# GpSimd operand sums in ten small steps, waits by token half, and attention two query tiles behind

### What is the reference?

```python
# x (4, 2048, 2048) float32, heads of 32
xn = (x - mean) / sqrt(var + 1e-5)
q, k, v = relu(heads(xn @ Wq.T)), relu(heads(xn @ Wk.T)), heads(xn @ Wv.T)
vk  = einsum('bhen,bhdn->bhed', pad_ones(v), k)
out = einsum('bhed,bhdn->bhen', vk, q)
a   = (out[:, :, :-1] / (out[:, :, -1:] + 1e-15)).reshape(...) @ w_proj.T + b_proj
h   = square(relu(xn @ ternary(W_fc).T))          # hidden 8192
f   = (h * rsqrt(mean(h*h) + eps)) @ ternary(W_proj).T
y   = x + a + f
```

### What was edited?

GpSimd's sums of a piece, two bursts of eight and four operations in two units, become ten steps of one or two operations, two in each of five units, each placed after an addition of the squares' norm or after an issue of an accumulating transfer. ScalarE's four high halves of a piece are made two at a time, at the start of the fourth and the fifth unit. The first two down groups of a chunk wait for the squares of their own token half alone. The load of xn for the queries is issued after the last load of `xo`, where it was issued before it. The first query weight's split comes ahead of the last key and value tiles. The matmuls of the attention run two query tiles behind, with three buffers each for `qh` and `ql`.

```diff
@@ -139,8 +139,8 @@
     atl = at("atl", [16, OWN], BF16, F0 + 98304)
     dnh = at("dnh", [16, 128], BF16, F0 + 131072)
     dnl = at("dnl", [16, 128], BF16, F0 + 135168)
-    qh = [at(f"qh{i}", [512], BF16, F0 + 139264 + 1024 * i) for i in range(2)]
-    ql = [at(f"ql{i}", [512], BF16, F0 + 141312 + 1024 * i) for i in range(2)]
+    qh = [at(f"qh{i}", [512], BF16, F0 + 149504 + 1024 * i) for i in range(3)]
+    ql = [at(f"ql{i}", [512], BF16, F0 + 152576 + 1024 * i) for i in range(3)]
     rec = at("rec", [512], F32, F0 + 143360)
     att = [at(f"att{i}", [512], F32, F0 + 145408 + 2048 * i) for i in range(2)]
@@ -217,9 +217,7 @@
-    BGF = {34 + 5 * b: b for b in range(16)}
-    BGH = {35 + 5 * b: b for b in range(16)}
-    BGL = {36 + 5 * b: b for b in range(16)}
+    BG = {34 + 5 * b + i: (b, i) for b in range(16) for i in range(5)}
@@ -316,7 +314,7 @@
                 e.dma_start(out=xo[m % 3][:].rearrange("p k h t -> p (k h t)"),
                             in_=xop[blk, KV_X[n % 7], :, :, :, :].rearrange("p k h t -> p (k h t)")
                             ).then_inc(s_xl[m % 3], 16)
-                if m == 2 * NPROD - 2:
+                if m == 2 * NPROD - 1:
                     e.wait_ge(s_wop, 4 * NPROD)
                     for half in range(2):
@@ -379,30 +377,35 @@
                     e.dma_start(out=acc[o, th, :, :], in_=stg[k % 4][:],
                                 accum_op=ALU.add).then_inc(s_acc[k % 4], 16)
-            def sums(b):
+            def sums(b, i, h):
                 src = bgx[b % 2]
                 f0, f1, f2, f3 = bgf
-                e.wait_ge(s_bgx[b % 2], 16 * (b // 2 + 1))
-                if b >= 1:
-                    e.wait_ge(s_bgl, b)
-                for f, o in ((f0, 0), (f1, 2), (f2, 3), (f3, 1)):
+                if i < 2:
+                    if i == 0 and h == 0:
+                        e.wait_ge(s_bgx[b % 2], 16 * (b // 2 + 1))
+                        if b:
+                            e.wait_ge(s_bgl, b)
+                    f, o = ((f0, 0), (f1, 2), (f2, 3), (f3, 1))[2 * i + h]
                     e.tensor_tensor(f[:], src[:, o, 0, :], src[:, o, 1, :], ALU.add).then_inc(s_pl, 1)
-                e.wait_ge(s_pl, 12 * b + 4)
-                e.tensor_tensor(f2[:], f2[:], f1[:], ALU.add).then_inc(s_pl, 1)
-                e.tensor_tensor(f1[:], f0[:], f1[:], ALU.subtract).then_inc(s_pl, 1)
-                e.wait_ge(s_pl, 12 * b + 6)
-                e.tensor_tensor(f0[:], f2[:], f0[:], ALU.subtract).then_inc(s_pl, 1)
-                e.wait_ge(s_pl, 12 * b + 7)
-                e.tensor_tensor(f3[:], f3[:], f0[:], ALU.subtract).then_inc(s_pl, 1)
-
-            def sums_low(b):
-                e.wait_ge(s_bgh, b + 1)
-                for o, f in enumerate((bgf[2], bgf[0], bgf[1], bgf[3])):
-                    r = e.tensor_tensor(bgo[:, o, 1, :], f[:], bgo[:, o, 0, :], ALU.subtract)
-                    r.then_inc(s_pl, 1)
-                e.wait_ge(s_pl, 12 * b + 12)
-                e.engine_nop().then_inc(s_bgl, 1)
+                elif i == 2 and h == 0:
+                    e.wait_ge(s_pl, 12 * b + 4)
+                    e.tensor_tensor(f2[:], f2[:], f1[:], ALU.add).then_inc(s_pl, 1)
+                elif i == 2:
+                    e.tensor_tensor(f1[:], f0[:], f1[:], ALU.subtract).then_inc(s_pl, 1)
+                elif i == 3 and h == 0:
+                    e.wait_ge(s_pl, 12 * b + 6)
+                    e.tensor_tensor(f0[:], f2[:], f0[:], ALU.subtract).then_inc(s_pl, 1)
+                elif i == 3:
+                    e.wait_ge(s_pl, 12 * b + 7)
+                    e.tensor_tensor(f3[:], f3[:], f0[:], ALU.subtract).then_inc(s_pl, 1)
+                else:
+                    e.wait_ge(s_bgh, 2 * b + h + 1)
+                    for o, f in ((0, f2), (2, f1)) if h == 0 else ((1, f0), (3, f3)):
+                        e.tensor_tensor(bgo[:, o, 1, :], f[:], bgo[:, o, 0, :], ALU.subtract).then_inc(s_pl, 1)
+                    if h:
+                        e.wait_ge(s_pl, 12 * b + 12)
+                        e.engine_nop().then_inc(s_bgl, 1)
             def load_w(p, i):
@@ -420,16 +423,16 @@
             for u in range(NUNIT):
                 load_raw(u + 6)
                 if is_up(u):
-                    for n in up_groups(u):
+                    for h, n in enumerate(up_groups(u)):
                         if n >= 4:
                             add_q(n)
+                        if u in BG:
+                            sums(*BG[u], h)
                 else:
                     for k in range(4):
                         accumulate(32 * (u // 16) + 4 * (u % 16 - 8) + k)
-                if u in BGF:
-                    sums(BGF[u])
-                if u in BGL:
-                    sums_low(BGL[u])
+                        if u in BG and k < 2:
+                            sums(*BG[u], k)
                 if 120 <= u < 124:
                     e.wait_ge(s_up, len(UP))
@@ -497,8 +500,8 @@
                 w = trn[u % RT][:].rearrange("p (k t) -> p k t", k=8)
                 t = slice(512 * th, 512 * th + 512)
                 for j in range(8):
-                    if r32 == 0:
-                        e.wait_ge(s_lo, 16 * c + (2 * j + 2 if c else 16))
+                    if r32 < 2:
+                        e.wait_ge(s_lo, 16 * c + (2 * j + 1 + th if c else 15 + th))
                     lhs = w[:, j, 128 * (o % 2):128 * (o % 2) + 128]
                     e.matmul(pb[3 + k % 2][:], lhs, hh[:, j, t], start=(j == 0), stop=False)
                     r = e.matmul(pb[3 + k % 2][:], lhs, hl[:, j, t], start=False, stop=(j == 7))
@@ -596,9 +599,9 @@
                 if f >= 2:
                     e.wait_ge(s_at, f - 1)
                 for ps, ah, al in ((pb[3 + f % 2], bdh, bdl), (pb[5 + f % 2], dnh, dnl)):
-                    e.matmul(ps[:], ah[:, g, :], qh[f % 2][:], start=True, stop=False)
-                    e.matmul(ps[:], al[:, g, :], qh[f % 2][:], start=False, stop=False)
-                    r = e.matmul(ps[:], ah[:, g, :], ql[f % 2][:], start=False, stop=True)
+                    e.matmul(ps[:], ah[:, g, :], qh[f % 3][:], start=True, stop=False)
+                    e.matmul(ps[:], al[:, g, :], qh[f % 3][:], start=False, stop=False)
+                    r = e.matmul(ps[:], ah[:, g, :], ql[f % 3][:], start=False, stop=True)
                 r.then_inc(s_nd, 1)
             e.wait_ge(s_xq, 16 * 8)
@@ -614,13 +617,13 @@
                 if f < 3:
                     e.wait_ge(s_kve, NTT - 3 + f)
                 if f == 32:
-                    e.wait_ge(s_al, 30)
+                    e.wait_ge(s_al, 28)
                 for k in range(16):
-                    if f == 32 and k == 8:
-                        attend(31)
-                    if f in (32, 33) and k == 15:
-
-                        e.wait_ge(s_al, f - 1)
+                    if f == 32 and k in (3, 8):
+                        attend(30 if k == 3 else 31)
+                    if f in (32, 33) and k >= 14:
+
+                        e.wait_ge(s_al, f - 3 + 2 * (k - 14))
                     e.matmul(pb[f % 3][:], w[:, 0, k, :], xh[:, k, t], start=(k == 0), stop=False)
                     e.matmul(pb[f % 3][:], w[:, 1, k, :], xh[:, k, t], start=False, stop=False)
                     r = e.matmul(pb[f % 3][:], w[:, 0, k, :], xl[:, k, t], start=False, stop=(k == 15))
@@ -629,8 +632,8 @@
                     while done < len(CTILES):
                         vk(done)
                         done += 1
-                if 1 <= f < 32:
-                    attend(f - 1)
+                if 2 <= f < 32:
+                    attend(f - 2)
         @block.vector
...
@@ -893,13 +901,9 @@
                         prep_add(n + 1, j)
                 if idx == 0 and j == 5 and p:
                     heads_low(p - 1)
-            def w_low(o):
-                e.wait_ge(s_wqh, o + 1)
-                e.tensor_tensor(wqo[o % 2][:, 1, :, :], wqr[o % 2][:], wqo[o % 2][:, 0, :, :],
-                                ALU.subtract).then_inc(s_wqs, 1)
-
+                if tt == NTT - 2:
+                    w_low(0)
             kv_low(pend)
-            w_low(0)
             heads_low(3)
             e.drain()
@@ -930,14 +934,16 @@
             w_low(1)
             for f in range(32):
                 e.wait_ge(s_qh, f + 1)
-                e.scalar_tensor_tensor(ql[f % 2][:], pb[f % 3][:], 0.0, qh[f % 2][:],
+                e.scalar_tensor_tensor(ql[f % 3][:], pb[f % 3][:], 0.0, qh[f % 3][:],
                                        ALU.max, ALU.subtract).then_inc(s_qe, 1)
+                if f >= 3:
+                    att_low(f - 3)
                 if f >= 2:
-                    att_low(f - 2)
-                if f >= 1:
-                    attend(f - 1)
+                    attend(f - 2)
                 if f % 2 == 1 and f < 31:
                     w_low((f + 3) // 2)
+            att_low(29)
+            attend(30)
             att_low(30)
             attend(31)
```

(40 more changed lines are left out.)

### What did one profiled run look like?

The page is one execution under the profiler, slowest core; times in us unless marked ns, Lnnn a source line. Parts: engine busy times, 40 slices in busy tenths (PEclk is TensorE's granted clock), DMA queues, the critical chain, the costliest instruction groups (busy, mean ns, idle before and its releaser), DMA issues.

```text
span 3955.3 us, 48461 instructions; the slowest of 8 cores (3935.3 to 3955.3 us)
## 1 busy us (share of the span) xinstructions
PE 3796.2 (96%) x18116; PEld 1777.4 (45%) x18116; DVE 2315.3 (59%) x2444; ACT 876.8 (22%) x1459; POOL 756.1 (19%) x758
## 2 busy tenths in 40 slices
PE   3799999999999999999999999999999989999999
PEld 2344444444444444444444444444444434444444
DVE  5786877778687787867534335334334435665332
ACT  2332323223132232323211121111111111111000
POOL 0121223445445454452210000000000000000000
PEclk9899999999999999999999999999999999999999
DMA  4536285573746647373753423422422241112332
GB/s 101 152 77 158 38 136 104 99 120 62 132 84 103 122 75 123 87 113 64 178 119 128 149 107 119 157 109 107 154 110 99 86 139 54 43 43 93 128 129 77
DMA packets 135045, 422.91 MB, mean 107 GB/s; under 512 B 10784, under 2 KB 43552, under 8 KB 119456
## 3 DMA queue, kind: packets, MB, share of 16 engines
q0 software_dynamic: 60160, 201.35, 26.3%
q1 hardware_dynamic: 74656, 218.46, 16.7%
HBM read 377.82 MB, written 109.05 MB: 123 GB/s over the span
## 4 chain that ended last, share of the span: by engine, by line
PE 86%; DMA 5%; POOL 2%; DVE 2%; issue 1%; DVEq 1%; ACT 1%; SPq 1%; ACTq 0%; POOLq 0%
PE pb L486 11%; PE pb L487 11%; PE pb L582 10%; PE pb L583 10%; PE pb L584 9%; PE pb L503 8%; PE pb L504 8%; PE pb L624 6%; PE pb L625 6%; PE pb L626 6%; DMA acc<-stg 3%; DMA xop<-bnc 1%; PE pb L473 1%; SPq L325 1%; POOL bgo L402 1%
## 5 line engine op out<-in xcount | busy, mean ns | idle before, releaser
L503 PE MATMUL pb<-hh,trn 128*128 128x512 bf16 x2048 | 783.8, 383 | 44.3 <-ACT stg L1002 35.7
L504 PE MATMUL pb<-hl,trn 128*128 128x512 bf16 x2048 | 783.4, 383 | 0.0
L486 PE MATMUL pb<-xnh,trn 128*128 128x512 bf16 x2048 | 782.2, 382 | 1.2 <-DVE xnl L658 1.2
L487 PE MATMUL pb<-xnl,trn 128*128 128x512 bf16 x2048 | 781.4, 382 | 0.0
L582 PE MATMUL pb<-wo,xo 128*128 128x512 bf16 x1792 | 680.6, 380 | 9.3 <-DMA xo<-xop 6.1
L583 PE MATMUL pb<-wo,xo 128*128 128x512 bf16 x1792 | 680.6, 380 | 0.0
L584 PE MATMUL pb<-wo,xo 128*128 128x512 bf16 x1792 | 680.4, 380 | 0.0
L667 DVE TENSOR_REDUCE s<-raw 128x256 f32<-128x2048 bf16 (+1 forms) x128 | 470.1, 3672 | 118.8 <-DMA raw<-w1d 58.4
L503 PEld LDWEIGHTS pb<-hh,trn 128*128 128x128 bf16 x2048 | 201.9, 99 | 290.8 <-issue 61.0
L371 POOL TENSOR_TENSOR gs<-gs,qt 128x512 f32<-128x512 f32 x128 | 195.6, 1530 | 609.3 <-ACT qt L996 603.0
L487 PEld LDWEIGHTS pb<-xnl,trn 128*128 128x128 bf16 x2048 | 201.6, 98 | 241.2 <-issue 5.5
(11 more groups left out here) (118 smaller groups left out, 4587.2 us busy)
## 6 DMA issues: line engine op xcount, KB each, us to landing
xo<-xop SPq DMA_DIRECT2D x56, 2048.0 KB, 7.8
acc<-stg POOLq DMA_DIRECT2D x256, 256.0 KB, 6.4
raw<-w1d POOLq DMA_DIRECT2D x64, 512.0 KB, 9.1
raw<-w2d POOLq DMA_DIRECT2D x64, 512.0 KB, 6.3
wr<-wkv POOLq DMA_DIRECT2D x16, 2048.0 KB, 9.9
wqr<-wqd POOLq DMA_DIRECT2D x32, 1024.0 KB, 5.1
xt<-xd SPq DMA_DIRECT2D x16, 1024.0 KB, 7.5
bgx<-xop SPq DMA_DIRECT2D x16, 1024.0 KB, 12.6
```

Of the source, the lines that this page charges most:

```text
L486: e.matmul(pb[n % 3][:], w[:, k, :], xnh[:, k, t], start=(k == 0), stop=False)
L487: r = e.matmul(pb[n % 3][:], w[:, k, :], xnl[:, k, t], start=False, stop=(k == 15))
L503: e.matmul(pb[3 + k % 2][:], lhs, hh[:, j, t], start=(j == 0), stop=False)
L504: r = e.matmul(pb[3 + k % 2][:], lhs, hl[:, j, t], start=False, stop=(j == 7))
```

### How fast was the old version?

| quantity | value |
|---|---|
| time, three runs | 3980.22 us median (3958.1 to 4662.71) |
| time of the profiled execution | 3956.82 us |
| its span, slowest core (core 5) | 3955.3 us |
| spans of the eight cores | 3935.3 to 3955.3 us |
| TensorE busy | 3796.2 us (96%) |
| VectorE busy | 2315.3 us (59%) |
| ScalarE busy | 876.8 us (22%) |
| GpSimd busy | 756.1 us (19%) |
| mean granted TensorE clock, core 5 | 0.988 |

### What happened to the run time?

Change in run time: -1.1%.

The changed kernel takes 3913.69 us (median of 13 runs, lowest 3909.98 us). The ratio to the kernel before is 0.9886, with a 95% interval from 0.986 to 0.9911: 1.1% faster, or 45 us of the 3958 us that the kernel before takes. Some executions of every kernel here, before and after, ran with a die at a lower clock and took up to 4,674.66 us; ratios and comparisons leave them out.

What follows compares the result with a forecast made beforehand. TensorE was taken as the bound, busy 3796.2 of 3955.3 us. Gains of 24 + 7 + 6 + 6 + 4 = 47 us, with 1 us counted against them, led from 3956.82 us to 3910 us, range 3888 to 3942 us.

Steps and rivals of the forecast that it cites:

- 1 for ScalarE: At the start of a unit, ScalarE waits a little for GpSimd, behind free PSUM buffers; counted as 1 us of cost.
- only its idle time: On TensorE, no matmul is removed, so only 159.1 us of idle time can be won; the five waits touched total 61.3 us.
- the shorter burst of 4.51 us: On GpSimd, four low halves made without a break after one accumulation's issue take 4.51 us; the following accumulations go out late.
- The term for it: In the down units, TensorE's 35.7 us of waits for staging buffers: about 24 us go with steps between the issues.
- The 12 us that were to stay for crowded transfers: In the staging waits, about 12 us stay, as each piece is still stored beside the accumulations; one transfer took 15.82 us.
- The waits for the squares: In the first down groups, waiting for their own token half alone loses about 7 of 8.5 us.
- The end: At the queries: earlier last operand load removes 6.1 us, earlier first weight split 5.8, attending two tiles behind about 4.
- The 4 us for attending two tiles behind: In the query attention, running two tiles behind removes most of a 5.2 us wait, about 4 us.
- The way to the other side: At unit starts, ScalarE stopped for GpSimd releases PSUM about 5 us late in half of 32 places; time near 3990 us.

### Why was the prediction right in its total and wrong in two of its terms?

**The total.** The prediction said 3910 us in a range from 3888 to 3942 us, and 1.2% faster; measured were 3913.69 us and 1.1% (0.9% to 1.4%). It rested on the right ground: the change removes no matmul, so it can only win back what TensorE loses. That the number came out so closely is partly luck. The forecast was 46 us of idle time (47 less 1 for ScalarE); on core 5 36.7 us of idle time were won, and 13.7 us of busy time, which the prediction put at nothing ("only its idle time"), made up for the rest. And one wait that it counted as won only changed its name.

**The main cause is the dealing out of GpSimd's sums.** With that part alone the kernel gained 0.67% (0.24% to 1.09%), about 26 us; with the bursts put back into the changed kernel it took 3938.3 and 3938.5 us, 25 us more than 3913.69 us, or about 22 us by the ratios to the kernel before. The mechanism was named beforehand, by the shorter burst of 4.51 us, and is seen in the trace at the longer one: a burst of about 12 us on GpSimd (737.28 to 749.74 us) held back the issue of the accumulating transfers, all four staging buffers filled, and TensorE waited 6.1 us for a PSUM bank. The steps between the issues took the mean staging wait of the eight cores in the stretch of the sums from 16.0 us to 1.0 us when alone, and to 4.2 us in the full change.

**The term for it was made up of wrong pieces.** The prediction took all 35.7 us of staging waits on core 5 for the sums' and said that 24 us go and 12 us stay for crowded transfers. In the trace 14.2 us of them, the two waits of 6.2 and 8.0 us near 320 and 560 us, come before any sum. They arise in another way, as the chain of core 5 before shows (start, us, what):

```profile
308.03 17.00 DMA xop<-bnc
...
325.59 0.59 ACT bnc L981
326.18 0.50 ACT stg L1002
...
326.82 0.58 PE pb L503
```

ScalarE stands at the layer norm's next high half until the buffer `bnc` has been stored (17.00 us), and its copy out of PSUM comes behind it. The changed kernel still has these two waits, of 5.3 and 5.4 us. Of the 21.5 us that did belong to the sums, 14.1 us went on core 5 (7.4 us remain, 6.1 us of them in one place, behind an accumulation that took 19.18 us). So the idle time won is 17.6 us of the 24 us forecast, and 3.5 of the 17.6 us come from the two waits for `bnc`, which also vary between kernels that don't touch them (16.4 us with the sums alone). The 12 us that were to stay for crowded transfers aren't there either: with the sums dealt out and the transfers as they were, 1.0 us of staging waits is left in the stretch of the sums as a mean of the cores (4.2 us in the full change).

**What made up for it is the clock, which the prediction didn't count.** After the longer waits TensorE ran at half rate for a while. Around 1,658 us in the changed kernel, behind a wait of 6.05 us, core 5 took 0.43 us for each 512 columns for 5.7 us, where 0.22 us is the rate before and after. With fewer waits there were fewer of these stretches: core 5 was busy at half rate for 63.6 us before and 39.8 us after, and half of the difference is 12 us. The busy time for the same 18,116 matmuls fell by 13.7 us there, and by 7.7, 5.1 and 4.5 us with the sums, the token-half waits and the end parts alone (3788.53, 3791.14 and 3791.76 us against 3796.23 us). Not all of this is the change's: 1.8 of the 13.7 us and 2.6 of the 5.1 us lie before the first down group, where nothing was changed (152.75 us of busy time there before, 150.94 in the changed kernel, 150.15 with the token-half waits alone). The 50.4 us of core 5 are 36.7 us of idle time and 13.7 us of busy time.

**The waits for the squares: right.** Forecast were 7 us. With the first down groups waiting for their own token half alone, and nothing else changed, the wait for the low half fell from 8.5 to 0.6 us on core 5, and the kernel gained 0.28% (0.12% to 0.44%), about 11 us; the interval also holds the 7 us.

**The end: the sum right, one step wrong.** Forecast were 6 + 6 + 4 = 16 us for the operand load, the first query weight and the attention. The three alone gained 0.42% (0.22% to 0.62%), about 17 us. The first two waits, of 6.1 and 5.8 us, are gone. The 4 us for attending two tiles behind are not there: the wait of 5.2 us for `ql` became one of 4.7 us for the second query weight. Both stand behind the same work of VectorE. VectorE on core 5, before and after (start, us, what):

```profile
3254.09 3.22 DVE L907 TENSOR_SCALAR dnh<-ct,ks 128x128 bf16<-128x128 f32 x16
3257.39 4.29 DVE L910 SCALAR_TENSOR_TENSOR dnl<-ct,ks,dnh 128x128 bf16<-128x128 f32 x16
3261.60 2.28 DVE L898 TENSOR_TENSOR wqo<-wqr,wqo 128x2048 bf16<-128x2048 f32 x1
3263.80 1.28 DVE L933 SCALAR_TENSOR_TENSOR ql<-pb,qh 128x512 bf16<-128x512 f32 x2
```

```profile
3202.80 3.22 DVE L911 TENSOR_SCALAR dnh<-ct,ks 128x128 bf16<-128x128 f32 x16
3206.11 4.29 DVE L914 SCALAR_TENSOR_TENSOR dnl<-ct,ks,dnh 128x128 bf16<-128x128 f32 x16
3210.32 2.29 DVE L861 TENSOR_TENSOR wqo<-wqr,wqo 128x2048 bf16<-128x2048 f32 x1
3212.52 1.28 DVE L937 SCALAR_TENSOR_TENSOR ql<-pb,qh 128x512 bf16<-128x512 f32 x2
```

The 32 small products for the denominators come first, then the second weight's low half, then `ql`. Before, TensorE asked for `ql` first; now it asks for the weight first, and waits until nearly the same point in VectorE's order. What filled the gap is again the clock: between 3,100 and 3,300 us core 5 was busy at half rate for 11.0 us before and for 5.4 us with the three parts alone, which is about 3 us.

**The way to the other side didn't come about.** It was that ScalarE, stopped at unit starts until GpSimd has caught up, would release PSUM late, in half of 32 places by about 5 us, for a time near 3990 us. ScalarE does wait for GpSimd at the starts of units now, on core 5 in 16 places for 49.4 us together (25.8 and 23.6 us), at most 3.7 us at a time. No wait of TensorE is put down to it.

**What stays open.** With the bursts kept and the pieces' loads and stores moved out of the stretch, 8.9 of 16.0 us of staging waits stayed as a mean of the cores; with the loads and stores kept and the sums dealt out, 1.0 us. So the transfers cost little without the bursts and lengthen the waits with them. How the 16.0 us divide is known only roughly, as each figure is of one execution. Why 4.2 us stay in the full change, and what held up the transfer of 19.18 us, wasn't tested. The parts alone add up to 54 us (26 + 11 + 17), where 45 us were measured; the intervals allow both, so whether the parts overlap isn't settled.

### What carries over to other kernels?

An engine that issues transfers and also computes should compute in short steps between the issues: here four buffers, one filled every 3.5 us, hide about 14 us, and a transfer held back by a burst of 12 us took 9.7 us more to land. Sort a line of waits by time before giving it a cause, since 14.2 of 35.7 us had another one, and before counting a wait as won, look at what the waiting engine will ask for next and whether that stands behind the same work. A wait of some microseconds on TensorE can cost more than its length, by a stretch at half rate behind it (here 2.9 us behind 6.05 us). The Trainium skill, page "DMA: Bandwidth & Descriptors", section "SWDGE vs HWDGE vs iDMA", says that accumulation during a transfer is for GpSimd's path alone, so moving the issue elsewhere would not have been open; no run here shows it.

### What did the runs show that was not expected?

The stretches at half rate were worth about 12 of 50.4 us on core 5, nearly a quarter of the gain, in a kernel whose mean granted clock was already 0.988 (0.992 after). And an accumulating transfer of 256 KB, 5.6 us from issue to landing in the median of the changed kernel, took 19.18 us in one place, issued 0.57 us behind a load of raw weights and beside two transfers of the pieces, which four staging buffers don't cover.
